# Graph aggregation over normalised rows with a column of ones, and maxima of four chunks placed among it

**Profiler page.** One profiled execution on the slowest core, in us unless ns is written; L12 is line 12 of the kernel. 1 busy time (PEld: TensorE's weight loads), 2 busy tenths in 40 slices (PEclk: granted clock), 3 DMA queues, 4 the chain that ended last, 5 costly groups with the idle time before them and its releaser, 6 DMA issues.

```text
span 1292.4 us, 17176 instructions
## 1 busy us (share of the span) xinstructions
PE 1103.3 (85%) x5488; PEld 605.4 (47%) x5489; DVE 810.3 (63%) x1395; ACT 475.7 (37%) x1059; POOL 717.4 (56%) x540
## 2 busy tenths in 40 slices
PE   6998878979788888888889889889978896988892
PEld 4543333434344444444434344434433244888881
DVE  8666875676756774785676777677737213644444
ACT  2200000000254353534534544454556652444441
POOL 7388872786133546456456557446656952434341
PEclk8999879989788897888889889898989998999996
DMA  5676747747320201002001100300000002222116
GB/s 207 205 268 260 252 175 243 255 150 276 102 72 7 67 5 49 23 7 56 9 7 37 29 7 11 131 1 16 3 2 5 14 1 72 101 55 57 54 48 208
DMA packets 45368, 114.51 MB, mean 89 GB/s; under 512 B 8885, under 2 KB 26333, under 8 KB 36573
## 3 DMA queue, kind: packets, MB, share of 16 engines
q1 hardware_dynamic: 39789, 102.41, 24.0%
q0 software_dynamic: 4352, 9.05, 2.1%
q10 hardware_dynamic: 1152, 2.10, 0.4%
HBM read 90.79 MB, written 14.32 MB: 81 GB/s over the span
## 4 chain that ended last, share of the span: by engine, by line
PE 48%; DVE 11%; issue 4%; ACT 3%; DMA 2%; POOL 2%; SPq 1%; ACTq 0%; POOLq 0%; DVEq 0%
PE ps L1394 10%; PE ps L1437 9%; PE ps L1530 9%; PE ps L1593 6%; DVE mx L1155 5%; PE ps L1413 4%; PE ps L1612 4%; PE ps L1604 2%; ACT pb L784 2%; DVE rd L1136 1%; DMA kst<-result_rows 1%; POOL dispatched_rows L693 1%; PE ps L1470 1%; POOL pb L686 1%; SPq L553 1%
## 5 line engine op out<-in xcount | busy, mean ns | idle before, releaser
L686 POOL TENSOR_TENSOR pb<-pb 128x512 f32<-128x512 f32 (+2 forms) x280 | 324.1, 1187 | 234.1 <-PE ps L1394 233.9
L1155 DVE TENSOR_REDUCE mx<-ps 128x1 f32<-128x512 f32 (+3 forms) x576 | 337.9, 636 | 162.0 <-PE ps L1437 127.2
L784 ACT ACTIVATE pb<-ps 128x512 f32<-128x512 f32 (+2 forms) x576 | 290.5, 564 | 335.3 <-PE ps L1530 268.8
L1437 PE MATMUL ps<-kst,qst 96*128 96x512 f32 (+3 forms) x576 | 253.9, 483 | 60.0 <-DVE mx L1155 49.8
L1530 PE MATMUL ps<-qst,kst 97*128 97x512 f32 (+2 forms) x576 | 232.7, 452 | 26.6 <-ACT pb L784 18.5
L1321 PE MATMUL ps<-ring,gs 128*128 128x512 f32 x512 | 243.8, 616 | 8.7 <-DMA ring<-adj_t 5.9
L667 POOL TENSOR_TENSOR acc_p<-acc_p,ring 128x1024 f32<-128x1024 f32 x80 | 200.5, 2506 | 23.5 <-DMA ring<-adj_t 15.4
L1437 PEld LDWEIGHTS ps<-kst,qst 96*128 96x128 f32 x576 | 112.2, 206 | 206.5 <-DVE mx L1155 93.3
L1530 PEld LDWEIGHTS ps<-qst,kst 97*128 97x128 f32 x576 | 116.4, 208 | 100.5 <-ACT pb L784 67.1
L1394 PE MATMUL ps<-pb,v 128*32 128x512 f32 (+3 forms) x1152 | 158.9, 626 | 0.0
L1321 PEld LDWEIGHTS ps<-ring,gs 128*128 128x128 f32 x512 | 97.4, 197 | 109.6 <-issue 101.7
(11 more groups left out here) (192 smaller groups left out, 1242.7 us busy)
## 6 DMA issues: line engine op xcount, KB each, us to landing
ring<-adj_t SPq DMA_DIRECT2D x64, 1024.0 KB, 4.9
qst<-hl SPq DMA_DIRECT2D x96, 64.0 KB, 2.0
pb<-dispatched_rows SPq DMA_DIRECT2D x72, 66.0 KB, 1.9
kst<-result_rows SPq DMA_DIRECT2D x8, 512.0 KB, 7.7
kst<-hl SPq DMA_DIRECT2D x48, 64.0 KB, 2.0
w<-w_t SPq DMA_DIRECT2D x1, 2728.0 KB, 9.3
cs<-cos_t SPq DMA_DIRECT2D x8, 256.0 KB, 3.2
cs<-sin_t SPq DMA_DIRECT2D x8, 256.0 KB, 3.5
```

Of the source, the lines that this page charges most:

```text
L686: nc.gpsimd.tensor_tensor(pb[:, even % PB, h, lo:CH], pb[:, even % PB, h, lo:CH], pb[:, odd % PB, h, lo:CH], ALU.add).then_inc(s_add, 1)
L784: nc.scalar.activation(pb[:, sn % PB, h, lo:CH], ps[:, n % SB, lo:CH], ACT.Exp, scale=SCALE).then_inc(s_exp, 1)
L1155: nc.vector.reduce_max(mx[:, TPC * h + t, k:k + 1], bank[:, 0:w], X_AXIS).then_inc(free(o), 1)
L1437: last = nc.tensor.matmul(bank[:, 0:w], qst[0:STACK, c % QS, h, P * t:P * t + P], kst[0:STACK, h // 2, CH * k:CH * k + w], start=True, sto ...
```

**Starting point.**

| | us |
|---|---|
| median of 3 runs (lowest, highest) | 1292.11 (1291.24, 1297.89) |
| the profiled execution | 1294.25 |
| its span | 1292.4 |
| TensorE (PE) busy | 1103.3 (85%) |
| VectorE (DVE) busy | 810.3 (63%) |
| GpSimd (POOL) busy | 717.4 (56%) |
| ScalarE (ACT) busy | 475.7 (37%) |
| mean granted TensorE clock | 0.912 of full |

**Task.**

```python
def gnn(f, adj, neigh_W, lin_W):               # f = layernorm(x), 4096 x 128
    h = f @ neigh_W.T
    deg = adj.sum(axis=1, keepdims=True) + 1.0
    h = adj @ h / deg                          # adj is 4096 x 4096 float32, read once: 64 MB
    return concatenate([f, h], -1) @ lin_W.T   # lin1 = lin_W[:, :128], lin2 = lin_W[:, 128:]
x = x + gnn(layernorm(x), adj, ...)
# then on u = layernorm(x), T = 4096, 4 heads of 32, 2 key heads:
h = rmsnorm(u, ln1); q, k, v = h @ wq.T, h @ wk.T, h @ wv.T    # rotary on q and k
y = softmax(causal(q k^T / sqrt(32))) v
u = u + y @ wo.T
# router over 8 experts of width 341, the best 2 of each row, silu(f @ w1) * (f @ w3) @ w2
out = x + u + experts(rmsnorm(u, ln2))
```

**Change tried.** The normalised rows `xn` themselves are aggregated. Their last column is set to ones, so the last row of the aggregate is the degree; the weights are rewritten so that this column's information, which the zero sum of a normalised row gives, is not lost (each row of a weight minus its last). The projection (`wx`, 129 columns with the degree) is applied to the aggregate, with `tensor_scalar_add`, `reciprocal` and one multiply-add per tile behind it. Mean and variance come from `bn_stats`. All sums over the ring on GpSimd and VectorE are gone, and the ring waits for TensorE alone. The early items now cover the projections of chunks 0 to 3 and 146 of the queue of maxima; the rest goes to the attention chunks by quotas. Query stacks have 4 buffers instead of 3, probabilities 5 instead of 6, and the rotary splits of chunks 0 to 2 move from VectorE to GpSimd.

```diff
+MT_BEHIND = 3
+Z_AT, Z_FIRST_AT = (0, 4), (24, 28)
+PROJECTED_AT, H_ROWS_AT = 2, 15
+QUOTA = {0: 14, 1: 13, 2: 40, 3: 62, 4: 87, 5: 113}
-QS = 3
-PB = 6
+QS = 4
+PB = 5
...
+        queue = []
+        for c in range(NCH):
+            queue += scores(c)[:MT_BEHIND] + [("mt", c - 1)] * (c > 0) + scores(c)[MT_BEHIND:] + [("mr", c)]
+        queue.append(("mt", NCH - 1))
...
+        for c in range(4):
+            early(c + 1, (22, 24, 26, 28), project(c))
+        early(2, range(10, 28), take(17))
+        early(3, range(10, 31), take(21))
+        for ic in range(4, NCH):
+            early(ic, range(4, 31), take(27))
...
-        EARLY = {2: 4, 3: 12, 4: 12, 5: 12, 6: 12}
...
             for ic in range(NCH):          # sync: the ring's loads
-                        sp.wait_ge(s_adj_pe, NGRP * ip + jp + 1)
-                        if jp < POOL_GRPS:
-                            sp.wait_ge(s_adj_pool, POOL_ADDS * ip + 2 * jp + 1)
-                        else:
-                            sp.wait_ge(s_adj_dve, 3 * ip + (1 if jp == NGRP - 2 else 3))
+                    sp.wait_ge(s_adj_pe, NGRP * ip + jp + 1)
...
-                        nc.gpsimd.tensor_tensor(acc_p[:, :, :], a, b, ALU.add).then_inc(s_adj_pool, 1)
...
+            def normalise(c):
+                    nc.scalar.activation(xn[:, n, 0:C - 1], xs[:, n, 0:C - 1], ACT.Identity, bias=nb[:, b, 0, t:t + 1],
+                                         scale=rs[:, b, 0, t:t + 1]).then_inc(s_xn, 1)
...
+            def evacuate_aggregate(ic):
+                act.wait_ge(s_adj_pe, NGRP * (ic + 1))
+                if ic:
+                    act.wait_ge(s_nat, ic)
+                nc.scalar.copy(aggT[:, :], ps[:, 4 * (ic % 2), :]).then_inc(s_aggT, 1)
...
+            def statistics(tile, b):
+                for t in range(TPC):
+                    step(nc.vector.bn_stats(bst[:, b, t, :], xs[:, tile + t, :]))
+                settled()
+                for t in range(TPC):
+                    nc.vector.bn_aggr(mv[:, b, t, :], bst[:, b, t, :]).then_inc(s_var, 1)
...
+            def x1_rows_of(ic, first, projected, signal):
+                nc.vector.tensor_scalar_add(at, projected[:, :, C], 1.0).then_inc(s_deg, 1)
+                nc.vector.reciprocal(at, at).then_inc(s_deg, 1)
+                for t in range(n):
+                    last = nc.vector.scalar_tensor_tensor(row, projected[:, t, 0:C], dg[:, first + t:first + t + 1], row,
+                                                          ALU.mult, ALU.add)
...
-            def aggregate(ic, jg, among=()):
+            def aggregate(ic, jg):
...
-                    last = nc.tensor.matmul(ps[:, 4 * (ic % 2), :], gs[:, j, :], ring[:, jg % RING, q, :],
+                    last = nc.tensor.matmul(ps[:, 4 * (ic % 2), :], xn[:, j, :], ring[:, jg % RING, q, :],
                                             start=(j == 0), stop=(j == TILES - 1))
...
+                    if j == (Z_AT if ic else Z_FIRST_AT)[0]:
+                        turn_xn(ic)
+                    if j == (Z_AT if ic else Z_FIRST_AT)[1]:
+                        z_product(ic)
+                    if ic and j == PROJECTED_AT:
+                        natural(ic - 1)
+                    if ic and j == H_ROWS_AT:
+                        h_rows(ic - 1)
+                    for o in EARLY.get((ic, j), ()):
+                        if o in ITEM:
+                            item(o)
...
-            def degree(ic):
-                nc.tensor.matmul(ps[:, 2, :], ones[:, :], acc_v[:, 0, :], start=True, stop=True).then_inc(s_deg, 1)
+            def projected(t, dst):
+                return nc.tensor.matmul(dst, aggT[:, P * t:P * t + P], wx[:, 0:C + 1], start=True, stop=True)
```

More of the change, by code:

```diff
@@ L116, in build @@
         w2l = gsb("w2l", [P, P])
[L117 to L122, removed]
+        l1n = gsb("l1n", [P, P])
+        wnd = gsb("wnd", [P, P])
+        l1d = gsb("l1d", [P, P])
+        early_end = SMALL_BYTES + (8 + QS * NH) * CH * 4
+        gsb("gap", [P, (early_end - taken[0]) // 4])
         ring = gsb("ring", [P, RING, GRP, CH])
[L124 to L127, removed]
+        xn = gsb("xn", [P, TILES, C])
+        wx = gsb("wx", [P, C + 4])
+        l1x = gsb("l1x", [P, C])
         ones = gsb("ones", [P, P])
[L129 to L135, removed]
+        xnT = gsb("xnT", [P, CH])
+        aggT = gsb("aggT", [P, CH])
+        hn = gsb("hn", [P, TPC, C])
+        bst = gsb("bst", [P, 2, TPC, 6])
+        mv = gsb("mv", [P, 2, TPC, 2])
+        sd = gsb("sd", [P, 2, 2, TPC])
+        rs = gsb("rs", [P, 2, 2, TPC])
+        nb = gsb("nb", [P, 2, 2, TPC])
+        dg = gsb("dg", [P, TPC])
         s_x = [sem(f"x_loaded{c}") for c in range(len(X_PARTS))]
@@ L348, in build, with scores @@
         PROJECT = ("qa", "qb", "v", "kk")
-        def items_of(c):
[L352 to L359, removed]
+        def scores(c):
+            return [("max", c, t, h, k) for t in range(TPC) for h in range(NH) for k in range(c + 1)]
@@ new lines, in project, with early, take @@
+        def project(c):
+            return [(k, c) for k in PROJECT]
+        EARLY = {}
+        def early(ic, slots, its):
+            assert len(slots) >= len(its)
+            for slot, it in zip(slots, its):
+                EARLY.setdefault((ic, slot), []).append(it)
+        queue = []
+        for c in range(NCH):
+            queue += scores(c)[:MT_BEHIND] + [("mt", c - 1)] * (c > 0) + scores(c)[MT_BEHIND:] + [("mr", c)]
+        queue.append(("mt", NCH - 1))
+        def take(n):
+            got, queue[0:n] = queue[0:n], []
+            return got
@@ L360, in items_of @@
+        for c in range(4):
[4 more added lines that the diff above has]
+            early(ic, range(4, 31), take(27))
+        def items_of(c):
             if c == 0:
-                return [("nat", NCH - 1)] + [(k, NCH - 1) for k in NORM]
-            if c + 1 >= NCH:
+                return [("na", NCH - 1), ("nb", NCH - 1)] + [(k, NCH - 1) for k in NORM] + take(QUOTA[c])
+            if c == NCH - 1:
+                assert not queue
@@ L365, in items_of @@
                 return [("weights", e) for e in range(NE)]
[L366 to L370, removed]
+            got = take(QUOTA[c] if c < NCH - 2 else len(queue))
+            return got
         def after_at(c):
             return [2 + (AFTER_AT[k] - 2) * AFTER_STRETCH.get(c, 1.3) for k in AFTER]
-        EARLY = {2: 4, 3: 12, 4: 12, 5: 12, 6: 12}
@@ L377, in build @@
[L377 to L384, removed]
+        ORDER = []
         N_STEPS = steps_before(NCH)
@@ L402, in build @@
             total = sum(NH * cost(c, key) + VALUES_COST + DEN_COST / 2 for key in range(n_keys))
-            due = [SPREAD[c] * total * n / len(its) for n in range(len(its))]
-            if its[-1][0] == "mt":
-                due[-1] = due[-2] + MAXIMA_LAG
+            lead = FIRST_AT.get(c, 0.0) * total / n_keys
+            due = [lead + (SPREAD.get(c, 0.97) * total - lead) * n / len(its) for n in range(len(its))]
+            if 1 <= c and c + 3 < NCH:
+                turns += [(steps_before(c) + PROJ_AT + 0.4 * n, k, c + 3) for n, k in enumerate(PROJECT)]
             if c:
                 turns += [(steps_before(c) + at, k, c - 1) for at, k in zip(after_at(c), AFTER)]
+            turns.sort(key=lambda turn: turn[0])
             now = 0.0
@@ L419, in emit_due @@
                     due.pop(0)
+                    if its[0][0] == "mr":
+                        consume()
                     ORDER.append(its.pop(0))
@@ L466, in build @@
         ITEM, ITEMS_BEFORE = {}, {}
-        for o in first_items[:n_early] + ORDER:
+        for o in [it for at in sorted(EARLY) for it in EARLY[at]] + ORDER:
             if o[0] == "mr":
@@ L511, in _, with ring_load @@
         def _(sp):
+            def ring_load(ic, jg):
+                if ic or jg >= RING:
+                    ip, jp = (ic, jg - RING) if jg >= RING else (ic - 1, jg + NGRP - RING)
+                    sp.wait_ge(s_adj_pe, NGRP * ip + jp + 1)
+                sp.dma_start(ring[:, jg % RING, :, :], adj_t[ic, jg, :, :, :]).then_inc(s_adj[jg % RING], 16)
             for k, (lo, hi) in enumerate(X_PARTS):
                 sp.dma_start(xs[:, TPC * lo:TPC * hi, :], x[:, TPC * lo:TPC * hi, :]).then_inc(s_x[k], 16)
[L515 to L518, removed]
+                ring_load(0, k)
+            for dst, src in ((wn[:, :], neigh_w), (w2l[:, :], lin2_t), (l1n[:, :], lin1_t), (ident[:, :], ident_in)):
+                sp.dma_start(dst, src).then_inc(s_w, 16)
             def tables(c):
@@ L555, in _ @@
             for ic in range(NCH):
[L556 to L576, removed]
-                for jg in range(NGRP):
-                    if ic or jg >= RING:
-                        ip, jp = (ic, jg - RING) if jg >= RING else (ic - 1, jg + NGRP - RING)
-                        sp.wait_ge(s_adj_pe, NGRP * ip + jp + 1)
-                        if jp < POOL_GRPS:
```

(166 more changed lines are left out.)

323 lines of the change are left out of this document (85 added, 238 removed).

**Effect.** The kernel now needs 6.5% less time.

The kernel after takes 1209.8 us (median of 4 runs, 1206.14 to 1213.95) against 1292.43 us for the kernel before. The ratio is 0.9354, with a 95% interval of 0.9314 to 0.9394: 83 us or 6.5% less.

What follows compares the result with a forecast made beforehand. No single engine was taken to pace the aggregation; later TensorE is 87 to 89% busy. Aggregation +17 us and attention -63 give -46, so 1246 us, range 1218 to 1275 in 8 of 10.

Steps and rivals of the forecast that it cites:

- About 100 maxima more go among the aggregation: Aggregation: about 100 products for maxima move there from attention, adding 44 us of TensorE there and taking 44 us from attention.
- At 0.44 us of PE each: Price of one product for a maximum on TensorE, in aggregation and attention alike: 253.9 us busy over 576 products.
- 300 us of PE busy, minus 15, plus 44, gives about 330: Aggregation stage: TensorE's 300 us lose 15 for degree and first products and gain 44 for moved maxima.
- 35 us idle: TensorE's idle time in the aggregation stage, 35 us instead of 50, with the ring no longer held by GpSimd.
- The room on GpSimd and VectorE: 221 us of adds leave GpSimd; about 51 us of folds and 32 us of degree arithmetic leave VectorE; added maxima take 65.
- Attention 60 to 65 us shorter: Attention: 44 us less TensorE work at 88% busy saves 50 us of time, plus 10 to 15 us of waits.
- The 10 to 15 us of waits: Attention: fewer maxima per key, about 4 instead of 5 to 6 in middle chunks, save 10 to 15 us of waiting.
- Experts unchanged: The experts' stage after attention was to keep its time.
- The fear that TensorE would stall at the early maxima: Aggregation: 8 us of stall in each of eight chunks, attention giving back 30 us: about 1300 us; slower had chance 0.05.

**Why the prediction had the direction right and the size wrong.**

The kernel was forecast at 1246 us, 46 us less than before, and took 1209.8, 83 us less, outside the range of 1218 to 1275. Faster was right. The aggregation stage was mis-sized: it was to become 17 us longer, to about 365 us, and ended at 315; attention started 28.5 us earlier than before.

**The main cause.** Of the 83 us, about 38 come from the degree sums that left the old kernel's aggregation, and 35 of these are GpSimd's part alone: the old kernel took 1257.5 us without any of the sums, against 1295.5 with them in the same series, 1256.7 us without GpSimd's only, and 1282.1 us without VectorE's only, both against 1292.2. GpSimd's sums did not cost by holding the ring: with the same adds reading a fixed tile, so that the loads no longer waited for them, the old kernel took 1290.9 us against 1292.5, and with the sums in place TensorE had waited only 5.9 us for the ring. They cost by stretching steps of VectorE between buffers in SBUF (a 128x512 subtraction of 2716 ns against 692, a cast of 2457 against 428). Behind these TensorE waited for banks, transposes and projections: VectorE ended 23.0 us of its waits ahead of attention, 22.8 with the sums on the fixed tile, and 1.8 without GpSimd's sums. The granted clock was lower too (0.93 against 1.00 from 30 to 290 us), and the same 833 matmul records ahead of attention were busy for 298 us against 285. The Trainium skill has this mechanism in "SBUF — State Buffer", section "SBUF: two separate sides": VectorE and GpSimd share one port pair, and an instruction of VectorE in a two-port mode, or with two SBUF inputs against one of GpSimd that reads SBUF, and that of GpSimd exclude each other for their whole length. This case agrees: the steps named are stretched, while the maxima of 128x512, which read PSUM, take 684 ns beside the sums and 688 without them.

**The second cause** is the move of about a hundred maxima: the kernel after with only the old number among the aggregation took 1242.5 us, so the move is worth 32.7 us (30.5 by the ratios to the kernel before). With 104 score products fewer among it the aggregation ended 22.8 us earlier and attention took 51.1 us longer: in the aggregation one costs 0.22 us, in attention it had cost 0.49.

**The third,** some 15 us, is the difference between those 1242.5 us and the 1257.5 us of the old kernel without sums, 13.1 us between the profiled spans. By the traces the new kernel gains at the start of the aggregation (12.8 against 22.4 us; the rows no longer have to be multiplied by the weights first) and in the old stretch of 9 us between the last aggregation matmul and the first score product, with ten maxima and the degree product in it, which is now empty. It loses 7.5 us between the first and the last aggregation matmul (279.6 against 272.1). The two kernels also differ in buffers and in the engine of the splits, so these 15 us are not taken apart further.

**Step by step:**

- "About 100 maxima more go among the aggregation": right, 140 score products against 38 (and ten more between it and attention before, none now).
- "At 0.44 us of PE each": wrong for this stage. The number was the busy time of the group over its count, and the records of neighbouring matmuls overlap. The timeline has 1.10 us for an aggregation product with a maximum's, and 1.33 with two, so 0.23 us for the second; doubling each of 140 products moved the end of the stage by 29.6 us, 0.21 each. For 100 of them that is 22 us too much in the sum. The Trainium skill says in "Perfetto Trace Analysis", section "Identifying the Most-Contended Engine", that matmul busy time is no good measure of how close TensorE is to its roofline, since pipelined instructions look smaller in the trace. This trace agrees with the first half: the same 576 products show 253.9 us busy before and 277.7 after. It differs in the second, and the measurement decides: here a product of 0.23 us looks larger, with a record of 0.80 us.
- "300 us of PE busy, minus 15, plus 44, gives about 330", and 35 us idle: this is the step that failed, and both terms are too large. Up to attention the new kernel has 301 us busy and 14 idle. The 300 us were taken as fixed work, but the old kernel's 833 matmul records ahead of attention were busy for 298 us at a granted clock of 0.93 and for 286 us at 0.97 once the sums were left out. The idle time was to shrink by 15 us because GpSimd no longer held the ring; leaving the sums out took it from 45 to 17 us ahead of attention, because VectorE's steps were no longer stretched.
- The room on GpSimd and VectorE was named, but only for the ring and for more maxima. That GpSimd's adds stretch VectorE's own steps could be read in the old trace (a cast of 128x512 at 2457 ns, while VectorE's own sum of twice that size took 1225) and was not.
- Attention 60 to 65 us shorter: near, 55.0, but 50 us of it were worked out from the price of 0.44 us of TensorE's time. With 104 products put back attention grew by 51.1 us, 0.49 each; if one takes TensorE 0.22 us in attention as well, which no run tested, its work is only about 23 us of that, and what the rest is stays open. The 10 to 15 us of waits do not show: TensorE's idle time in attention went from 90 to 85 us. So the near number is at least in part luck.
- Experts unchanged: right within 3 us.
- The fear that TensorE would stall at the early maxima behind the chain of projection and statistics: it did not. From 205 to 315 us three chunks with 27 early items each take about 36.8 us, and TensorE is busy for all of it.

**What to carry to other kernels.**

Work on GpSimd is not free because GpSimd has time: look at whether VectorE's SBUF-to-SBUF steps have grown beside it, and compare the same form where GpSimd is idle. Price a matmul by the distance between starts in the timeline of the stage where it will stand, not by busy time over count. The same item can have two prices: here a maximum cost 0.22 us in the aggregation, where TensorE was busy throughout, and 0.49 in attention, where it was 87% busy.

**What the runs showed of the hardware that was not expected.**

- A scale step of VectorE on 128x4 elements took 952 ns beside GpSimd's sums and 374 without them. In the kernel after, a step of 128x8 took 167 ns, and 1227 ns when the sums were put back.
- GpSimd took 2506 ns for a sum of 128x1024, while VectorE needed 1225 ns for one where GpSimd was idle.
- GpSimd's sums put back into the kernel after made its aggregation only 4.4 us longer, although they stretched that step of VectorE: no wait of TensorE in that stage was ended by VectorE. Another 11.7 us of that run came in attention, whose first 180 us had a granted clock of 0.84 instead of 0.91, which no run here explains.
- Why a maximum's cost in attention is 0.49 us against 0.22 in the aggregation was not taken apart.
